# A routed tower: 16-bit slot tables, five buffers for expert weight pieces, and the choice of experts two units behind the combine

### Which function is being tuned?

```python
h = _L0_tok_ref(x, W_proj, b_proj, pos_emb)
h = h + _L0_attn_ref(_layernorm(h), Wq, Wk, Wv, Wb, Wa, Wo, ..., W1, b1, W2, b2)
z = _layernorm(h)
for _ in range(2):                               # LOOPS
    z_norm = _rmsnorm(z, norm_w)
    scores = softmax(z_norm @ router_w)
    topk_vals, topk_idx = top_k(scores, 2)
    topk_vals = topk_vals / (sum(topk_vals) + 1e-9)
    mixed = 0
    for e in range(8):
        mixed = mixed + cw[:, e:e+1] * ((silu(z_norm @ w1[e]) * (z_norm @ w3[e])) @ w2[e])
    z = z + mixed
h = h + z
```

### What does the change do?

Five things are edited. (1) Five buffers instead of three for the expert pieces, in other idle tiles, and the pieces are dealt to units 4 to 7 as 5, 7, 7, 5 instead of 7, 7, 7, 3. (2) The loads of the split expert weights into SBUF are issued by SyncE, which also stores the normed rows, instead of by ScalarE. (3) In round two `best` runs two units behind `combine` instead of one. (4) The slot table is compared on float16 tables made by GpSimd, with the column of pairs innermost; TensorE reads both operands at a step of eight elements. (5) The gathers wait for the token numbers alone and the scatters for the targets; the gate values are computed behind the first two `rows_in` of the loop.

```diff
-        e_raw = [whole(gram)[:, 0:PIECE], whole(gram)[:, PIECE:2 * PIECE], whole(square[2])[:, 0:PIECE]]
-        e_high, e_low = ([w[:, c * PIECE:(c + 1) * PIECE] for w in (whole(square[0]).bitcast(F16), whole(square[1]).bitcast(F16), whole(w_out))]
-                         for c in range(2))
-        E_UNITS = {4: (0, 3, 7), 5: (7, 10, 14), 6: (14, 17, 21), 7: (21, 24, 24)}
+        e_raw = [whole(gram)[:, 0:PIECE], whole(gram)[:, PIECE:2 * PIECE]] + [whole(q)[:, 0:PIECE] for q in square]
+        early_hi, early_lo = (t[:, 0:4].rearrange("p u k t -> p (u k t)") for t in (m.nt_hi, m.nt_lo))
+        v_cols = len(GROUPS) * 1024
+        e_half = ([whole(w_out)[:, c * PIECE:(c + 1) * PIECE] for c in range(2)] + [w[:, v_cols:v_cols + PIECE] for w in m.wqk]
+                  + [t[:, c * PIECE:(c + 1) * PIECE] for t in (early_hi, early_lo) for c in range(2)]
+                  + [m.wp_lo[:, 0:PIECE], whole(gram).bitcast(F16)[:, 4 * PIECE:5 * PIECE]])
+        e_high, e_low = e_half[0::2], e_half[1::2]
+        E_UNITS = {4: (0, 4, 5), 5: (5, 10, 12), 6: (12, 17, 19), 7: (19, 24, 24)}
...
             def expert_in(t):
-                if t >= 3:
-                    sp.wait_ge(e_lo, ONE + t - 2)
-                sp.dma_start(e_raw[t % 3], m.experts[t]).then_inc(e_loaded[t % 3], 16)
+                if t >= EB:
+                    sp.wait_ge(e_lo, ONE + t - EB + 1)
+                sp.dma_start(e_raw[t % EB], m.experts[t]).then_inc(e_loaded[t % EB], 16)
...
         @block.sync
         def _(sp):
+            n = PIECES // PARTS
+            for c in range(PARTS):
+                for dst, src in ((m.experts_hi, m.ehi_d), (m.experts_lo, m.elo_d)):
+                    sp.dma_start(dst[:, c * n:(c + 1) * n, :], src[:, c * n:(c + 1) * n, :]).then_inc(w_loaded, 16)
...
         @block.gpsimd
         def _(pool):
+            exact = dict(allow_small_or_imprecise_dtypes=True)
+            nc.gpsimd.iota(row_tab[:], [[1, 128], [0, TC]], base=0, channel_multiplier=0, **exact).then_inc(tables, 1)
+            nc.gpsimd.iota(tile_tab[:], [[1, Q], [0, TC]], base=0, channel_multiplier=0, **exact).then_inc(tables, 1)
...
                 for q in range(4):
                     gather(q)
+                pool.wait_ge(targets_ready, 1 + stood(targets_ready))
...
-                        last = nc.tensor.matmul(who_ps, at_row[n % 2][:, t, :], at_tile[n % 2][:, t, :],
+                        last = nc.tensor.matmul(who_ps, at_row[n % 2][:, :, t], at_tile[n % 2][:, :, t],
...
-            n = PIECES // PARTS
-            for c in range(PARTS):
-                for dst, src in ((m.experts_hi, m.ehi_d), (m.experts_lo, m.elo_d)):
-                    act.dma_start(dst[:, c * n:(c + 1) * n, :], src[:, c * n:(c + 1) * n, :]).then_inc(w_loaded, 16)
...
-                    nc.vector.tensor_tensor(at_row[n % 2][:], m.row_no[:].unsqueeze(1).to_broadcast([TT, TC, 128]),
-                                            row_f[:, c, t0:t0 + TC].unsqueeze(2).to_broadcast([TT, TC, 128]), ALU.is_equal)
-                    chain.link(nc.vector.tensor_tensor(at_tile[n % 2][:], m.tile_no[:].unsqueeze(1).to_broadcast([TT, TC, Q]),
-                                                       tile_f[:, c, t0:t0 + TC].unsqueeze(2).to_broadcast([TT, TC, Q]), ALU.is_equal))
-                    nc.vector.tensor_tensor(at_tile[n % 2][:], at_tile[n % 2][:], m.name_of[:, c, t0:t0 + TC].bitcast(F16).unsqueeze(2).to_broadcast([TT, TC, Q]),
+                    eight = lambda t: t[:, c, t0:t0 + TC].unsqueeze(1)
+                    if r == 0 and n == 0:
+                        dve.wait_ge(tables, 2)
+                    nc.vector.tensor_tensor(at_row[n % 2][:], row_tab[:], eight(row_f).to_broadcast([TT, 128, TC]), ALU.is_equal)
+                    chain.link(nc.vector.tensor_tensor(at_tile[n % 2][:], tile_tab[:], eight(tile_f).to_broadcast([TT, Q, TC]), ALU.is_equal))
+                    nc.vector.tensor_tensor(at_tile[n % 2][:], at_tile[n % 2][:], eight(m.name_of).bitcast(F16).to_broadcast([TT, Q, TC]),
                                             ALU.mult).then_inc(spread_ready, 1)
...
-                chain.link(nc.vector.tensor_scalar(empty[:], who[:], 0.0, None, ALU.is_equal))
                 chain.link(nc.vector.tensor_scalar(goes[:], who[:], -float(FIRST_CODE), 0.0, ALU.add, ALU.max))
                 chain.link(nc.vector.tensor_copy(token[:], goes[:]))
-                chain.link(nc.vector.tensor_scalar(token[:], token[:], 1, None, ALU.logical_shift_right))
-
+                nc.vector.tensor_scalar(token[:], token[:], 1, None, ALU.logical_shift_right).then_inc(places_ready, 1)
+
+                chain.link(nc.vector.tensor_scalar(empty[:], who[:], 0.0, None, ALU.is_equal))
                 chain.link(nc.vector.tensor_tensor(empty[:], empty[:], m.spare_row[:], ALU.mult))
                 chain.link(nc.vector.tensor_tensor(goes[:], goes[:], empty[:], ALU.add))
-                nc.vector.tensor_copy(target[:], goes[:]).then_inc(places_ready, 1)
+                nc.vector.tensor_copy(target[:], goes[:]).then_inc(targets_ready, 1)
...
                 rows_in(0, 0)
                 rows_in(1, 1)
+                gates(r)
                 gated(0, 0)
...
-                    combine(r - 1, 0)
-                    for u in range(1, UNITS):
+                    for u in range(UNITS):
                         combine(r - 1, u)
-                        best(r, u - 1)
+                        if u >= 2:
+                            best(r, u - 2)
                     later_squares(r)
-                    ins = best(r, UNITS - 1)
+                    for u in range(UNITS - 2, UNITS):
+                        ins = best(r, u)
```

More of the change, by code:

```diff
@@ L43 @@
 PIECES = 24
+EB = 5
 PIECE = 3 * E * KD * FE // PIECES
 ONE = 1
-DMA_SEMAPHORES = ("gathered", "scattered", "back", "stored", "out_stored", "small_stored", "w_stored", "w_loaded", "x_loaded", "e_loaded", "e_stored", "loaded", "r_loaded")
+DMA_SEMAPHORES = ("gathered", "scattered", "back", "stored", "out_stored", "small_stored", "w_stored", "w_loaded", "x_loaded", "e_loaded", "e_stored", "tables", "loaded", "r_loaded")
 SEMAPHORES = {
@@ L58 @@
         a_ready a_act a_hi a_lo y_ready y_taken order var_ready root_ready made
-        e_hi e_lo e_loaded0 e_loaded1 e_loaded2 e_stored0 e_stored1 e_stored2""".split(),
+        e_hi e_lo e_loaded0 e_loaded1 e_loaded2 e_loaded3 e_loaded4 e_stored0 e_stored1 e_stored2 e_stored3 e_stored4""".split(),
     "weights": "p_loaded p_hi p_lo s_loaded s_hi pos_loaded consts made x0_lo".split(),
@@ L63 @@
 SEMAPHORES["moe"] = """sq_act sum_ready root_ready zn_ready zt_ready zt_taken logit_ready logit_out shifted exp_ready
-        order picked counted spread_ready spread_used places_ready gathered0 gathered1 gathered2 gathered3 xt_ready xt_hi
+        order picked counted spread_ready spread_used places_ready targets_ready gathered0 gathered1 gathered2 gathered3 xt_ready xt_hi
         xt_lo up1_ready up3_ready silu_ready g_ready gt_ready gt_hi gt_lo y_ready y_taken scattered0 scattered1 back0 back1 back2 back3
-        used stored0 stored1 base_ready out_stored w_loaded""".split()
+        used stored0 stored1 base_ready out_stored w_loaded tables""".split()
 class Chain:
@@ L110, in route_constants @@
     nc.gpsimd.iota(m.tile_no[:], [[1, SLOT_TILES]], base=0, channel_multiplier=0, **exact).then_inc(made, 1)
-    nc.gpsimd.iota(m.row_no[:], [[1, 128]], base=0, channel_multiplier=0, **exact).then_inc(made, 1)
     nc.gpsimd.iota(m.name_of[:], [[1, 2], [2 * TT, TILES]], base=FIRST_CODE, channel_multiplier=2, **exact).then_inc(made, 1)
     nc.gpsimd.iota(m.spare_row[:], [[128, SLOT_TILES]], base=2 * IMAGES * SEQ, channel_multiplier=1, **exact).then_inc(made, 1)
-    pool.wait_ge(made, 10 + ONE)
+    pool.wait_ge(made, 9 + ONE)
     nc.gpsimd.affine_select(out=m.earlier[:], in_=m.earlier[:], compare_op=ALU.is_gt, fill=0.0, base=0,
@@ L121, in route_constants @@
                             pattern=[[0, E], [1, TILES]], channel_multiplier=0).then_inc(made, 1)
-    pool.wait_ge(made, 12 + ONE)
+    pool.wait_ge(made, 11 + ONE)
 def phase_tokens(nc, m):
@@ L383, in phase_attend @@
      a_ready, a_act, a_hi, a_lo, y_ready, y_taken, mix_order, var_ready, root_ready, made, e_hi, e_lo, *e_sems) = m.sems["mix"]
-    e_loaded, e_stored = e_sems[0:3], e_sems[3:6]
+    e_loaded, e_stored = e_sems[0:EB], e_sems[EB:2 * EB]
     m.var_ready, m.root_ready = var_ready, root_ready
@@ L737, in expert_hi @@
             def expert_hi(t):
-                act.wait_ge(e_loaded[t % 3], 16 * (t // 3 + 1))
-                if t >= 3:
-                    act.wait_ge(e_stored[t % 3], 32 * (t // 3))
+                act.wait_ge(e_loaded[t % EB], 16 * (t // EB + 1))
+                if t >= EB:
+                    act.wait_ge(e_stored[t % EB], 32 * (t // EB))
                 if t < 2 * E:
@@ L743, in expert_hi @@
                         half = slice(None), slice(k * FE, k * FE + FE)
```

(45 more changed lines are left out.)

### What does the profiler show before the change?

How to read it: one execution, slowest core, us unless ns; L and a number is a source line. 1 busy time by engine, 2 the same in 40 slices (tenths; PEclk the granted TensorE clock), 3 DMA queues, 4 the chain that set the end, 5 groups by cost and what they waited for, 6 DMA issues and landing times. The chain is left out here.

```text
span 1260.8 us, 24672 instructions
## 1 busy us (share of the span) xinstructions
PE 991.0 (79%) x8380; PEld 717.0 (57%) x8381; DVE 744.6 (59%) x1978; ACT 564.2 (45%) x1106; POOL 462.2 (37%) x353
## 2 busy tenths in 40 slices
PE   6879896966889897389687199999954359999990
PEld 6756564534676676277677156666634336666660
DVE  6844589885487785765553834444445654444446
ACT  4459975746536633567532332332323422332320
POOL 5840348045656441332211134444410137443430
PEclk9989999988989898599895599999985579999995
DMA  7303421212101001743518411111132211111117
GB/s 225 116 27 84 127 52 51 66 57 89 21 1 33 12 12 58 258 162 123 195 51 351 137 43 58 55 53 58 56 102 72 65 43 55 57 52 58 56 44 229
DMA packets 80212, 109.18 MB, mean 87 GB/s; under 512 B 48865, under 2 KB 53569, under 8 KB 78593
## 3 DMA queue, kind: packets, MB, share of 16 engines
q1 hardware_dynamic: 67520, 66.39, 17.6%
q0 software_dynamic: 8256, 22.56, 5.9%
q10 hardware_dynamic: 4352, 19.14, 4.2%
HBM read 68.94 MB, written 39.12 MB: 86 GB/s over the span
## 5 line engine op out<-in xcount | busy, mean ns | idle before, releaser
L1300 POOL DMA_INDIRECT y_d<-e_ys,e_target x86 | 84.9, 987 | 220.5 <-DVE e_ys L1654 216.7
L1483 ACT ACTIVATE e_gt_h<-ps 128x512 f16<-128x512 f32 x86 | 51.3, 597 | 225.7 <-PE ps L1386 225.7
L1376 PE MATMUL ps<-experts_hi,e_xt_h 128*128 x344 | 131.6, 383 | 0.6 <-ACT e_xt_h L1474 0.4
L1376 PE MATMUL ps<-experts_hi,e_xt_l 128*128 x344 | 131.4, 382 | 0.0
L1376 PE MATMUL ps<-experts_lo,e_xt_h 128*128 x344 | 131.4, 382 | 0.0
L1642 DVE SCALAR_TENSOR_TENSOR e_raw<-ps,e_raw 128x512 f32<-128x512 f32 x86 | 59.5, 692 | 107.7 <-PE ps L1376 107.7
L1291 POOL DMA_INDIRECT e_raw<-zn_d,e_token x86 | 84.2, 979 | 96.1 <-DVE e_target L1615 71.7
L1646 DVE TENSOR_TENSOR e_gt_l<-ps,e_gt_h 128x512 f16<-128x512 f32 x86 | 59.5, 692 | 66.4 <-ACT e_gt_h L1483 66.4
L1396 PE MATMUL ps<-experts_hi,e_gt_h 128*128 x344 | 93.8, 273 | 3.1 <-DVE e_gt_l L1646 3.1
L1396 PE MATMUL ps<-experts_lo,e_gt_h 128*128 x344 | 93.8, 273 | 0.0
L1396 PE MATMUL ps<-experts_hi,e_gt_l 128*128 x344 | 93.8, 273 | 0.0
(11 more groups left out here) (258 smaller groups left out, 2898.8 us busy)
## 6 DMA issues: line engine op xcount, KB each, us to landing
g_gram<-experts_dram SPq DMA_DIRECT2D x16, 512.0 KB, 5.8
t_xin<-x_dram SPq DMA_DIRECT2D x8, 864.0 KB, 4.6
experts_hi<-ehi_d ACTq DMA_DIRECT2D x4, 1536.0 KB, 16.4
experts_lo<-elo_d ACTq DMA_DIRECT2D x4, 1536.0 KB, 19.6
gram_d<-g_gsb SPq DMA_DIRECT2D x128, 40.5 KB
g_gram<-gram_d SPq DMA_DIRECT2D x4, 1296.0 KB, 5.7
zn_d<-e_wide SPq DMA_DIRECT2D x16, 288.0 KB, 2.7
e_wide<-y_d SPq DMA_DIRECT2D x8, 576.0 KB, 6.7
```

The lines of the kernel that those rows point to most:

```text
L1300: nc.gpsimd.indirect_dma_start(m.y_d, bass.IndirectOffsetOnAxis(ap=target[:, q:q + 1], axis=0), ys[q % 2][:], None).then_inc(scattered[q % ...
L1376: last = nc.tensor.matmul(m.ps[:, 2 * p + c, :], x, w[:, bass.ds(e * (KD * FE) + k * FE, FE)], start=(n == 0), stop=(n == 3 * KD - 1))
L1483: nc.scalar.activation(gt_h[:], m.ps[:, GT, :], ACT.Copy).then_inc(gt_hi, 1)
```

### What were the times without the change?

| | |
|---|---|
| median of three runs | 1266.68 us |
| profiled execution, and its span | 1262.52 us, 1260.8 us |
| TensorE busy | 991.0 us (79%) |
| VectorE busy | 744.6 us (59%) |
| ScalarE busy | 564.2 us (45%) |
| GpSimd busy | 462.2 us (37%) |
| expert stage begins (its first transposes) | 665.8 us |
| first expert product of round one, of round two | 725.8 us, 1023.2 us |
| last scatter of round one landed | 934.6 us |
| the 4 + 4 loads of the split expert weights | 1536 KB each, 16.4 and 19.6 us to landing |

### What was predicted before the run?

Four stretches outside the expert loops, in each of which TensorE idles, set the end where the change acts. Gains of 16 + 2.5 + 11 + 18, about 48 us, give 1218 us, 1203 to 1235 in eight of ten cases.

### What happened to the run time?

Faster: a run takes 3.3% less time than it did.

The changed kernel takes 1220.64 us (median of four runs, 1218.07 to 1222.53) against 1265.83 us of the kernel before beside it (1262.07 to 1267.69). The ratio is 0.967, with a 95% interval of 0.9645 to 0.9695, or 45 us. The profiled execution has a span of 1216.3 us.

The account below looks back on a forecast made before the run.

Parts of the forecast that it names:

- an allowance for one cost: Combine: less about 3 us of the 21 us gain if the rows come back slower.
- The combine of round one: Combine, choice two units behind: wait hidden, VectorE's 3.5 us paces a unit instead of 6.63; about 18 us gained.
- The expert pieces: Attention units 4 to 7: five buffers cut TensorE's waits by about 10, 4, 4 and 2 us back; sum 16 us.
- The slot tables and gathers: Before each expert loop: table step 2.1 to 1.25 us, gathers and gates earlier; 7 us a round, 4 in round one.
- The start of the expert stage: Expert stage start: TensorE's 2.5 us wait for ScalarE, which was issuing the loads, goes; about 2.5 us gained.
- The way in which it could have ended slower: Stores behind all weight loads, TensorE's strided reads several times as long, loads fighting stores, no combine gain: about 1272 us; chance 0.02.

### Why was the prediction right?

I forecast 48 us less, as a sum of terms, and 45 us were measured. The stated range, 1203 to 1235 us, held the 1220.64, and the two largest mechanisms came as told. Part of the fit is luck: in the combine an allowance for one cost covered another, the expert pieces were over-priced in one unit and under-priced in the others, and one term bought nothing of its own.

- **The combine of round one (the weighted sum of the experts' results, from which round two chooses its experts), forecast 18 us, measured 19.9.** This is the main cause: putting the choice of experts two units behind the combine takes the step from the last landed scatter to the masks of round two, the first work behind the choice, from 55.9 to 36.0 us. VectorE used to sum a unit (2.5 us) and wait 3.3 us for that unit's transposes, router products and copy before it could choose and go on, 6.63 us a unit; it now works almost without a pause, 3.3 us a unit (forecast 3.5). With the old order alone put back the kernel took 1239.32 us and the step 55.8 us. The pace alone would give 7 x 3.3 = 23 us. I had taken off 3 us in case the rows came back more slowly, which did not happen; what took as much was a wait that I had not seen, 3.7 us for ScalarE's squares of the last unit (0.4 us before). That the term fits so well is luck in this part.
- **The expert pieces (float32 expert weights taken in and split during the attention), forecast 16 us, measured 13.0.** TensorE waited 37.5 us for attention heads that stood behind expert pieces on ScalarE, and waits 25.0. With three buffers again the kernel took 1233.34 us. With three buffers and the new dealing of pieces it took 1233.61 us, so the gain needs the two more buffers; the dealing alone does not make it. The mis-sized part is unit 4. I gave it 10 us; TensorE's wait there fell from 23.6 to 18.1, or 5.5 (the other three units were given 6 and gave the rest, 7.5). ScalarE's pieces of that unit did end after 6.4 us instead of 18.6, and it began the high halves of the heads at 508.0, but VectorE had the residual sum, the norm and one piece ahead of the low halves, which it began at 516.0. The limit had passed from ScalarE to VectorE. TensorE's mean granted clock between the first piece and the expert stage rose from 0.86 to 0.91 of full with the shorter waits and fell to 0.85 with three buffers again; its busy time there is 2.0 us less (114.2 to 112.2), which the 13.0 us hold as well. VectorE's timeline in the changed kernel, with its neighbours' beside it:

```profile
508.04 1.28 ACT L693 ACTIVATE g_ot_h<-ps 128x288 f16<-128x288 f32 x4
508.38 0.95 DVE L990 SCALAR_TENSOR_TENSOR pos<-ps,n 96x768 f32<-96x768 f32 x1
...
513.14 2.95 DVE L1044 SCALAR_TENSOR_TENSOR g_gram<-g_square,norm_ws,wp_lo 128x512 f16<-128x512 f32 x2
513.36 2.18 POOL L804 TENSOR_TENSOR h<-h,pos 96x768 f32<-96x768 f32 x1 [1.45 <-DVE bproj L998]
...
516.01 1.54 DVE L972 SCALAR_TENSOR_TENSOR g_ot_l<-ps,g_ot_h 128x288 f16<-128x288 f32 x4
516.60 0.25 PE L529 MATMUL ps<-wbd,wall_hi 108*128 108x108 f16 x1 [18.11 <-DVE g_ot_l L972]
```

- **The slot tables and gathers, forecast 4 us in round one and 7 in round two, measured 2.4 and 6.4.** A step of the table fell from 2.1 to 1.22 us (forecast 1.25), 5.3 us a round. The reason for giving round one less was that the stores of the normed rows meet the weight loads, and it holds: the token numbers were ready at 694.4, the gathers started at 699.8 on the last store. With the old compare put back the kernel was only 4 us slower, 0.8 us in round one and 4.6 in round two, though VectorE was 5.3 us slower in each. In round two the step from the first gather to the first product also fell, from 6.4 to 5.5 us, with the gate values off the path (forecast about 1; not tested by itself). Two details failed. I blamed the shared queue; with the loads on a queue of their own the first store landed at the same time after the first load (34.2 against 34.6 us), as it had in the kernel before. And I did not see that round two is within a microsecond of the same limit: its gathers too are released by a store, at 972.2, with the token numbers ready at 970.6.
- **The start of the expert stage, forecast 2.5 us, measured 2.7, but not kept.** ScalarE's first copy no longer stands behind eight DMA issues, and the masks of round one come 2.7 us sooner. With ScalarE issuing the loads again that is lost, and yet the first expert product came 54.4 us after the first load against 54.8: both kernels wait there for stores that wait for the weights. In this kernel the moved issue by itself brings nothing that the trace or the times (1222.69 us against about 1221) can show; it was an error to count it beside the 4 us of round one. What both forecast for round one, 6.5 us, was measured as 5.1 in the two stretches.

The way in which it could have ended slower did not come about: TensorE's reads at a step of eight elements took nearly twice as long and stayed hidden, since eight products take 0.87 us of a 1.22 us step.

The terms sum to 13.0 + 2.7 + 2.4 + 19.9 + 6.4 = 44.4 us. The loops gave 1.9 us back (209.7 and 210.9 us against 208.9 and 209.8), and 1.9 us came from ahead of the first piece, where traces of kernels with the same attention differ by 5 us.

### What carries over to other kernels?

Where one engine serves a chain in turns (sum, hand over, wait, choose), put the step that needs the reply one turn further back, and count the engine's own work per turn as the new pace; the gain is the rest of the turn times the number of turns, less what the last turn's chain, which nothing follows to hide, then shows (here 23 us less 3). When a serial computation is made faster, look for the second event that its consumer waits for: here the stores were within 2 to 6 us of the tokens, which capped one round and nearly the other. Moving the large loads to another queue did not take them out of the way of the stores that had to land; delaying a quarter of them, not yet needed, did (the gathers then started 4.5 us sooner after the masks, of which 2.0 were left at the first expert product).

### What did the runs show of the hardware?

- An all-float16 compare of 1024 columns took 682 ns, though one operand is a repeated block of eight numbers, against 1216 with float32 inputs, one of them a broadcast (step 0) innermost; type and layout were changed together. The Trainium skill, page "VectorE: DVE Perf Modes", section "What auto-detection actually checks", says that the engine handles two elements a cycle "if every tensor is 16-bit with step ±1". The trace agrees: 333 ns against 512 for the 344-column product, whose inputs were float16 before as well, but with a broadcast (step 0) innermost.
- TensorE's products of the table went from 0.47 to 0.87 us for eight, mean 209 to 269 ns, and its weight loads from 114 to 151 ns, with operands at a step of eight float16 elements, 16 bytes, instead of one. The Trainium skill, page "SBUF — State Buffer", section "Door 1: The DMA port swizzle", says that SBUF has lines of 16 bytes and that each access that crosses to a new line pays; these reads do so at every element, and the trace agrees in direction. The same passage puts the stride that costs nothing at eight elements of two bytes; if a step of eight is meant, these reads differ from it, and the measurement decides.
- A store of 288 KB issued 24 us after the start of 12.6 MB of loads on the same queue took 10.2 us to land, and one issued 27 us after it, on a queue of its own, 7.0 us, against 2.6 us at best in either kernel: both landed about 34 us after the loads began (34.6 and 34.2). The Trainium skill, page "DMA: Bandwidth & Descriptors", section "Issuing engines are not separate DMA queues", says that the issuing engines share the same DMA engines; the 34.2 and 34.6 us agree.
- VectorE's low half of one piece took 2.95 us while GpSimd added rows of 768 columns beside it, and 1.41 us for the pieces ahead of it, with GpSimd idle. That this is contention was not tested by itself.
